# One core, four attention layers: VectorE's chains with one operation a step, layer 2 one stage ahead and in quarters, x and the output transposed in another way

## The chip, the cores and the metric

The kernel runs on one core of one Trainium2 chip. The metric is the time of one execution on the device, in microseconds; the median of three runs is given, and one further execution was taken with the hardware profiler.

## The reference, cut to what matters

```python
# x (8, 100, 128), ctx (8, 1444, 128), 16 heads of 8, all fp32
x = L0(x, ctx)         # rmsnorm of x and ctx; attention to ctx; xn + o @ wo.T + bo
x = L1(x, ctx, mask)   # attention to ctx with mask; layernorm(x + o @ Wo.T + bo) * gamma + beta
x = L2(x, ctx)         # q from x, k and v from ctx, causal over the first 100 keys:
#   att_h = layernorm(softmax(causal(Q @ K.T / sqrt(8))) @ V + x) * ln_g + ln_b
#   x = gelu(att_h @ W1.T + b1) @ W2.T + b2 + att_h
x = L3(x, ctx)         # attention to ctx, layernorm(o + x) * ln_gamma + ln_beta
```

The causal mask of layer 2 leaves each of the 100 queries only keys below 100, so that layer needs 100 of the 1444 context rows. The boolean mask of layer 1 is all false in these inputs. The kernel counts its bytes and branches on the result.

## The kernel before, in words

The long layers (0, 1 and 3) give 24 units, one a layer and batch. A unit attends 16 heads of 100 queries to 1444 keys, cut in 12 chunks of 120 or 121 keys and 4 tiles `t` of 4 heads: `NSTEP` = 48 steps. Five units are under way at a time in a software pipeline: `load`, `prep`, `top`, `exp` and `post` (class `Stage`, `stage_of`). In stage n the unit n is `exp`. Every engine's program is written as a loop over stages and, in a stage, over the 48 steps `j`; everything that isn't one of the two score products of a step hangs at a fixed step. The tables `AT`, `AT2` and `AT2_FF` name these steps. All engines run their instructions in the order of the program, and semaphores with counts join them.

In a step PE computes scores for the exponential (`exp_product`, into one of three banks `sexp`) and the same kind of scores for the maximum, 13 steps (`LEAD`) ahead, into the ring of four PSUM banks (`max_product`). ScalarE takes the exponential into `probs` (L993), VectorE folds the maximum into `mx` (L1115, L1117), and every four steps PE multiplies four `probs` tiles with the values into `acc` (L741). `grouped` (L583) splits a product into groups of 32 output columns, of which four run beside each other. All other products of the kernel also take a bank of the ring: the place in the order of uses, modulo 4, decides the bank, and PE waits at each use until the bank's previous user has been read (`await_read`). So each reader's delay reaches PE four uses later.

The rest of a long unit: keys at `k0` to `k2` (ScalarE copies each twice, L939, POOL makes the low part, L481, SP sends it to DRAM and back into `krep`), the transpose of x at `xT` (before it ScalarE copies x into `xcur`, L971), queries at `q` (ScalarE `qh` L981, VectorE `qs` L1104, POOL `qx` L519, four operations), values at `v0` to `v2` (L626, copy L950), in layer 1 the mask's bytes (L956) and their transposes at `mk0` to `mk2` (L636, copy L962), the maxima's transposes at `mt0`, `mt1` (L697) with VectorE's `mneg` (L1123), their row at `mn`. After the last step the unit is `post`: ScalarE copies `acc` to `osb` (L997), PE turns it back at `O` with products against the identity, VectorE normalises it (`output`, L1155 and L1158), PE transposes it at `OT`, ScalarE copies (L1001), PE projects at `wo`, and `projected`, `centre` (sum, centre, squares, variance, L1129 to L1134), POOL's `root` (L498) and `scale` (L1141, L1143) end it. In these functions each VectorE operation increments a semaphore (`own`) and VectorE waits for it at once, before its next instruction.

Layer 2 is short and rides on the pipeline. Its unit hangs on layer 3's unit of the same batch: its attention (`att2`) runs while that unit is `load`, its feed forward (`ff2`) while it is `prep`. In `att2`, SP brings x2 and a piece of the context (L380, L381); PE transposes x2 (`cx`), computes keys, queries and values (`kqv`); POOL expands the keys to `kbd2` (L503); PE computes the scores of four tiles (`s0` to `s3`), VectorE adds the causal mask to each (L1187) and takes the maximum of all of them (L1218, step `max`); POOL subtracts it (L510), ScalarE exponentiates (L1018, step `exp`), PE transposes (`pt0` to `pt3`), ScalarE copies (L1022), PE multiplies by the values at steps 39 and 40 (`values2`, L807), and VectorE does all of `output2` and `centre` at step 41 and `scale` at 45. In `ff2` PE transposes the result at step 1 (`at`), computes the hidden layer at step 8 (`h`), ScalarE applies Gelu (L1033, with a table load before it and one behind it), PE the second product at 13 (`w2`), and VectorE writes x for layer 3 (L1205, L1208), which `xcur` copies at step 14.

Full layer 2 work stands in seven of the nine stages from 577.72 to 1053.72 us; the first of them has `att2` alone and the last `ff2` alone. Below, the steps of a stage are told by the starts of ScalarE's exponentials: the stage from 541.09 us has step 8 at 546.12, step 16 at 553.22, step 24 at 560.23, step 36 at 569.55; that from 685.20 us has them at 691.23, 703.37, 713.04 and 725.17.

## Time and profile before

| what | us |
|---|---|
| median of three runs | 1119.56 (1119.31 to 1123.66) |
| the profiled execution's own time | 1118.69 |
| its span, first to last instruction | 1116.6 |
| PE busy | 990.3 (89%) |
| VectorE busy | 820.6 (73%) |
| ScalarE busy | 761.6 (68%) |
| POOL busy | 413.9 (37%) |
| mean granted TensorE clock | 0.962 |

Busy time counts an engine as busy while any of its instructions runs. A window row gives, for a stretch of time, its length and each engine's busy time with the number of instructions, then the granted clock as a share of 2.4 GHz. The chain of waits follows the work that ended last back through whatever released it: its rows are start, length and what ran. The rows of groups give line, engine, operation, output and inputs, shapes and count, then the busy time, the mean of one in ns, and the idle time just before them with who ended it.

### The profile page before, as it was taken

How to read it: one execution, taken by the hardware profiler on the slowest of the kernel's cores; microseconds unless marked ns; L12 is line 12 of the kernel's file. 1: busy time of each engine (PE TensorE's matmuls, PEld its weight loads, DVE VectorE, ACT ScalarE, POOL GpSimd, SP SyncE). 2: the span in 40 equal slices, each digit the busy share in tenths (PEclk: the TensorE clock that was granted, in tenths of full speed). 3: DMA queues.
4: the chain of work that ended last, by engine and by line, in shares of the span. 5: the costliest groups of instructions: out<-in, count | busy, mean ns of one | idle time of the engine just before them, and what ended most of it. 6: DMA issues, size and time to landing. Idle time of an engine off the chain costs nothing.

```text
span 1116.6 us, 46888 instructions
## 1 busy us (share of the span) xinstructions
PE 990.3 (89%) x20362; PEld 611.5 (55%) x20362; DVE 820.6 (73%) x1687; ACT 761.6 (68%) x1692; POOL 413.9 (37%) x411
## 2 busy tenths in 40 slices
PE   0579999999989999999999898989898989898996
PEld 0235555655646565656565555555555556565653
DVE  5686887788767778888887667767776777676862
ACT  1157777877867887788777666666666666667776
POOL 5865455544513432343134141414243333323100
PEclk9988999999989999999999898989998999898999
DMA  8232222322313232323232120202020202121200
GB/s 211 68 81 82 65 60 82 83 55 60 92 39 90 87 98 63 94 83 98 76 84 82 30 82 20 82 19 83 20 85 19 84 20 84 29 75 34 54 4 6
DMA packets 64533, 74.36 MB, mean 67 GB/s; under 512 B 8210, under 2 KB 59994, under 8 KB 64198
## 3 DMA queue, kind: packets, MB, share of 16 engines
q1 hardware_dynamic: 64326, 71.33, 22.7%
q8 instruction: 163, 2.67, 1.0%
q14 instruction: 44, 0.36, 0.1%
HBM read 50.35 MB, written 18.15 MB: 61 GB/s over the span
## 4 chain that ended last, share of the span: by engine, by line
PE 63%; DVE 19%; ACT 9%; issue 5%; POOL 2%; SPq 1%; DMA 1%; POOLq 0%; ACTq 0%; DVEq 0%
PE ring L583 26%; PE acc L741 14%; PE sexp L583 13%; DVE mx L1117 6%; PE ring L626 4%; DVE mneg L1123 3%; DVE mx L1115 3%; PE ring L807 2%; ACT probs L993 2%; ACT kp L939 2%; PE ring L603 1%; SPq L462 1%; DVE max L1218 1%; ACT sc L1018 1%; PE ring L697 1%
## 5 line engine op out<-in xcount | busy, mean ns | idle before, releaser
L1117 DVE TENSOR_TENSOR mx<-ring,mx 120x400 f16<-120x400 f32 (+1 forms) x1056 | 555.8, 566 | 200.2 <-PE ring L583 194.2
L993 ACT ACTIVATE probs<-sexp 120x400 f32<-120x400 f32 (+1 forms) x1152 | 539.2, 513 | 184.2 <-PE sexp L583 181.6
L583 PE MATMUL ring<-qx,krep 96*32 96x400 f16 (+2 forms) x4608 | 419.2, 350 | 38.5 <-ACT kp L939 13.5
L583 PE MATMUL sexp<-qx,krep 97*32 97x400 f16 (+2 forms) x4608 | 416.2, 345 | 11.0 <-ACT probs L993 7.4
L741 PE MATMUL acc<-probs,vx 120*18 120x200 f32 (+1 forms) x4608 | 257.9, 341 | 0.8 <-ACT probs L993 0.7
L583 PEld LDWEIGHTS ring<-qx,krep 96*32 96x32 f16 (+2 forms) x4608 | 134.0, 99 | 135.4 <-DVE mx L1117 29.2
L583 PEld LDWEIGHTS sexp<-qx,krep 97*32 97x32 f16 (+2 forms) x4608 | 133.7, 98 | 100.6 <-ACT probs L993 32.9
L741 PEld LDWEIGHTS acc<-probs,vx 120*18 120x18 f32 (+1 forms) x4608 | 133.0, 100 | 69.4 <-issue 9.1
L481 POOL TENSOR_TENSOR kp<-kf,kp 128x480 f16<-128x480 f32 (+1 forms) x72 | 79.7, 1112 | 199.6 <-ACT kp L939 199.6
L519 POOL TENSOR_TENSOR qx<-qs,headmask 96x400 f16<-96x400 f16 x96 | 80.0, 861 | 48.5 <-DVE qs L1104 48.5
L498 POOL TENSOR_TENSOR rstd<-vare,half 100x1 f32<-100x1 f32 x24 | 13.0, 541 | 220.9 <-DVE vare L1134 220.9
L492 POOL TENSOR_TENSOR ct<-ctf,ct 128x480 f16<-128x480 f32 (+1 forms) x72 | 80.6, 1120 | 5.8
L950 ACT COPY vx<-ring 120x512 f32<-120x512 f32 (+1 forms) x72 | 42.3, 587 | 51.2 <-PE ring L626 51.2
L583 PE MATMUL ring<-ct,wk 128*32 128x480 f16 (+1 forms) x864 | 60.5, 385 | 14.3 <-POOL ct L492 9.2
L490 POOL CAST ct<-ctf 128x480 f16<-128x480 f32 (+1 forms) x72 | 44.5, 619 | 63.7 <-ACT ctf L926 44.0
L626 PEld LDWEIGHTS ring<-wv,ct 128*120 128x120 f16 (+1 forms) x864 | 53.6, 133 | 24.5 <-issue 15.9
L626 PE MATMUL ring<-wv,ct 128*120 128x128 f16 (+1 forms) x864 | 63.5, 223 | 0.7 <-DVE qs L1104 0.7
L1115 DVE CAST mx<-ring 121x400 f16<-121x400 f32 x96 | 52.1, 565 | 11.6 <-PE ring L583 11.5
L503 POOL TENSOR_TENSOR kbd<-k,heads 128x1600 f32<-128x1600 f32 x8 | 22.9, 2863 | 94.7 <-ACT v L1014 94.7
L1123 DVE TENSOR_REDUCE mneg<-ring 100x8 f16<-100x968 f16 x48 | 55.4, 1156 | 0.9 <-PE ring L697 0.9
L583 PEld LDWEIGHTS ring<-ct,wk 128*32 128x32 f16 x864 | 23.4, 98 | 33.4 <-issue 20.8
L697 PE MATMUL ring<-ident,mx 121*100 121x121 f16 x384 | 31.1, 226 | 9.4 <-DVE mx L1117 9.3
(131 smaller groups left out, 950.5 us busy)
## 6 DMA issues: line engine op xcount, KB each, us to landing
krep<-kept SPq DMA_DIRECT2D x144, 120.0 KB, 2.6
ctf<-in_ctxT SPq DMA_DIRECT2D x16, 722.0 KB
kept<-kp SPq DMA_DIRECT2D x48, 240.0 KB, 2.8
krep<-kept SPq DMA_DIRECT2D x72, 121.0 KB, 2.8
kept<-kp SPq DMA_DIRECT2D x24, 242.0 KB, 2.6
nat<-in_ctx SPq DMA_DIRECT2D x8, 720.0 KB
maskexp<-maskmax SPq DMA_DIRECT2D x8, 281.2 KB, 3.4
anymask<-in_mask SPq DMA_DIRECT2D x1, 1128.1 KB, 7.2
```

What stands on the lines that cost most here:

```text
L481: pool.tensor_tensor(dst[:, 1, c0:c0 + n], src[:, c0:c0 + n], dst[:, 0, c0:c0 + n], ALU.subtract).then_inc(sem[done], 1)
L490: pool.tensor_copy(ct[:, u.par, 0, c0:c0 + n], ctf[:, c0:c0 + n]).then_inc(sem["ct_high"], 1)
L492: pool.tensor_tensor(ct[:, u.par, 1, c0:c0 + n], ctf[:, c0:c0 + n], ct[:, u.par, 0, c0:c0 + n], ALU.subtract).then_inc(sem["ct_low"], 1)
L519: last = pool.tensor_tensor(qx[0:PARTS, u.third, t, :, :], qs[:, t, :].unsqueeze(1).broadcast_to([PARTS, HT, S]), headmask16[:, :].unsquee ...
L583: last = run(out[g:g + m], w[:, g:g + m], x, **flags)
L626: last = pe.matmul(ps[0:r, D * i:D * i + D], ct[:, u.par, p, c0:c0 + r], wv16[:, w, u.L, :], start=(j == 0), stop=(j == 2))
L741: last = pe.matmul(acc[32 * q:32 * q + VW, 2 * S * side:2 * S * side + 2 * S], vx[0:r, u.par, PAIRS * c + 2 * t + p, :], probs[0:r, j % PR ...
L950: act.copy(vx[0:r, u.par, a0:a1, :].rearrange("p a (f e) -> p a f e", f=2)[:, :, :, 0:DH], bank(f"v{g}", u)[0:r, 0:2 * DH * (a1 - a0)].rea ...
L993: act.activation(probs[0:r, j % PR, :], sexp[j % SR][0:r, 0:QW], ACT.Exp).then_inc(sem["probs_ready"], 1)
L1115: op = dve.tensor_copy(dst, src)
L1117: op = dve.tensor_tensor(dst, src, dst, ALU.max)
L1123: dve.tensor_reduce(mneg[:, 8 * i:8 * i + 8], bank(f"mt{i}", u)[0:S, :].bitcast(F16).rearrange("s (h n) -> s h n", h=8)[:, :, 0:chunk(0)[1 ...
```

## The change

- `own` no longer waits; `settled` does, and it stands ahead of the next operation of the chain. `output`, `projected`, `centre`, `scale`, `output2` and `feed_forward2` get a `part` and do one operation in each step, behind that step's maximum.
- Layer 2 hangs one stage earlier: `att2` on the new place `ahead` (unit n + 4), `ff2` on `load`. Of `output2`, parts 0 and 1 fall at steps 45 and 46 of the `att2` stage, parts 2 and 3 at steps 2 and 3 of the `ff2` stage, `centre` at 4 to 7, `scale` at 13 and 14, `at` at 18, `h` at 23, `w2` at 29.
- Maximum, subtraction and exponential of layer 2 are cut in four, one for each tile of heads.
- `xcur` and `x2` go: PE reads x for its transposes out of `xall`, and waits itself for x. SP no longer issues the copy to `x2`.
- The output's return (`O`) and layer 2's `pt0` to `pt3` use PE's transpose with the whole tile in one instruction, in the place of products in groups of 32 columns.
- Where the mask is all false, PE fills the mask's banks with one product for four chunks; the transposes stay in the branch with a mask. The bytes' copy is cut in three (steps 24, 26, 28).
- POOL's `root` of layer 2 and layer 3 stand ahead of `spread`, that of layer 1 behind it.

The semaphore counts that follow from this (`max2_ready`, `less2_ready`, `exp2_ready` 4, `cx2_in` 16, `mask_copied` 3) and the removed functions' text are cut out of the diff.

```diff
-AT = {"ct0": 0, "ct1": 3, "ct2": 6, "O": 7, "k0": 9, "OT": 11, "k1": 12, "wo": 14, "k2": 15, "xT": 17, "q": 19,
-      "v0": 22, "v1": 24, "v2": 26, "mk0": 28, "mk1": 30, "mk2": 32, "mt0": 36, "mt1": 37, "mn": 41}
-
-AT2 = {"cx": 4, "kqv": 10, "s0": 16, "s1": 18, "s2": 20, "s3": 21, "max": 22, "exp": 28, "pt0": 30, "pt1": 32,
-       "pt2": 34, "pt3": 36, "o": 40, "scale": 45}
-AT2_FF = {"at": 1, "h": 8, "w2": 13}
+AT = {"ct0": 0, "ct1": 3, "ct2": 6, "O": 7, "k0": 9, "k1": 12, "OT": 13, "k2": 15, "wo": 16, "xT": 17, "q": 19,
+      "v0": 22, "v1": 24, "v2": 26, "mk0": 28, "mk1": 30, "mk2": 32, "scale": 30, "mt0": 36, "mt1": 37, "mn": 41}
+
+AT2 = {"cx": 4, "kqv": 7, "s0": 17, "s1": 19, "s2": 21, "s3": 23, "e0": 27, "e1": 28, "e2": 29, "e3": 30,
+       "pt0": 31, "pt1": 33, "pt2": 34, "pt3": 35, "o": 43, "out": 45}
+AT2_FF = {"out": 0, "scale": 13, "at": 18, "h": 23, "w2": 29}
...
-                if j == AT2["o"] - 1:
+                if j == AT2["o"]:
...
-            def __init__(self, load=None, prep=None, top=None, exp=None, post=None):
+            def __init__(self, ahead=None, load=None, prep=None, top=None, exp=None, post=None):
                 self.load, self.prep, self.top, self.exp, self.post = load, prep, top, exp, post
                 self.att2, self.ff2 = [Unit(2, u.batch) if u is not None and u.L == 3 else None
-                                       for u in (load, prep)]
+                                       for u in (ahead, load)]
...
-            return Stage(unit(n + 3), unit(n + 2), unit(n + 1), unit(n), unit(n - 1))
+            return Stage(unit(n + 4) if n >= 0 else None, unit(n + 3), unit(n + 2), unit(n + 1), unit(n), unit(n - 1))
...
-                sp.wait_ge(*at("x_next", Unit(1, u.batch), 1))
                 sp.wait_ge(*at("kqv2_filled", u, 0))
-                sp.dma_start(x2[:, :], u.rows_of(xall)).then_inc(sem["cx2_in"], 16)
                 sp.dma_start(cx2[:, 0, :], ctxT_in[u.batch, :, 0:S]).then_inc(sem["cx2_in"], 16)
...
-            def less_maximum(u):
-
-                pool.wait_ge(*at("max2_ready", u, 1))
-                pool.tensor_tensor(sc2[:, :, :], sc2[:, :, :], max2[:, :].unsqueeze(2).broadcast_to([S, H, S]), ALU.add
+            def less_maximum(u, t):
+
+                h = slice(HT * t, HT * t + HT)
+                pool.wait_ge(*at("max2_ready", u, t + 1))
+                pool.tensor_tensor(sc2[:, h, :], sc2[:, h, :], max2[:, h].unsqueeze(2).broadcast_to([S, HT, S]), ALU.add
                                    ).then_inc(sem["less2_ready"], 1)
...
-                if s.post is not None and s.post.L:
+                if s.ff2 is not None:
+                    root(s.ff2)
+                if s.post is not None and s.post.L == 3:
                     root(s.post)
                 if s.load is not None and s.load.L == 0:
                     squares(s.load)
                 if s.prep is not None:
                     spread(s.prep, s.post)
+                if s.post is not None and s.post.L == 1:
+                    root(s.post)
                 if s.load is not None and s.load.L == 0:
                     normalise(s.load)
                 if s.att2 is not None:
-                    less_maximum(s.att2)
-                    root(s.att2)
+                    for t in range(T):
+                        less_maximum(s.att2, t)
...
-            def mask(u, g):
-
-                if g == 0:
-                    pe.wait_ge(*at("mask_copied", u, 1))
+            def mask(u, g, masks):
+
+                pe.wait_ge(*at("mask_copied", u, g + 1))
                 ps = begin(f"mk{g}", u)
-                for i, c in enumerate(GROUPS[g]):
-                    last = pe.transpose(ps[0:ROWS[c], :].bitcast(BF16)[:, S * i:S * i + S],
-                                        maskb[:, COL[c]:COL[c] + ROWS[c]], identb[0:S, 0:S])
+                if masks:
+                    for i, c in enumerate(GROUPS[g]):
+                        last = pe.transpose(ps[0:ROWS[c], :].bitcast(BF16)[:, S * i:S * i + S],
+                                            maskb[:, COL[c]:COL[c] + ROWS[c]], identb[0:S, 0:S])
+                else:
+                    c = GROUPS[g][0]
+                    last = grouped(pe.matmul, ps[0:ROWS[c], 0:2 * S].rearrange("p (i s) -> p i s", i=2),
+                                   maskb[:, COL[c]:COL[c] + ROWS[c]], identb[0:S, 0:S].unsqueeze(1).broadcast_to([S, 2, S]),
+                                   start=True, stop=True)
                 last.then_inc(sem["mk_filled"], 1)
             def inputs(u):
-                pe.wait_ge(*at("x_copied", u, 1))
+                if u is UNITS[0]:
+                    pe.wait_ge(sem["x_ready"], 1)
+                if u.L == 1:
+                    pe.wait_ge(*at("x_next", Unit(0, u.batch), 1))
+                if u.L == 3:
+                    pe.wait_ge(*at("x2_next", Unit(2, u.batch), 1))
                 ps = begin("xT", u)
-                grouped(pe.matmul, ps[:, 0:S], xcur[:, :], ident[0:S, 0:S], start=True, stop=True).then_inc(sem["xT_filled"], 1)
+                grouped(pe.matmul, ps[:, 0:S], u.rows_of(xall), ident[0:S, 0:S], start=True, stop=True).then_inc(sem["xT_filled"], 1)
...
-                    last = grouped(pe.matmul, ps[0:S, 128 * t:128 * t + 128], osb[:, S * t:S * t + S], ident[:, :], start=True,
-                                   stop=True)
+                    last = pe.transpose(ps[0:S, 128 * t:128 * t + 128], osb[:, S * t:S * t + S], ident[:, :])
...
-                pe.wait_ge(*at("cx2_in", u, 32))
+                pe.wait_ge(*at("x_next", Unit(1, u.batch), 1))
                 ps = begin("cx2", u)
-                grouped(pe.matmul, ps[:, 0:S], x2[:, :], ident[0:S, 0:S], start=True, stop=True).then_inc(sem["cx2_filled"], 1)
+                grouped(pe.matmul, ps[:, 0:S], u.rows_of(xall), ident[0:S, 0:S], start=True, stop=True).then_inc(sem["cx2_filled"], 1)
             def keys_queries_values2(u):
                 pe.wait_ge(*at("cx2_read", u, 1))
+                pe.wait_ge(*at("cx2_in", u, 16))
...
-                if t == 0:
-                    pe.wait_ge(*at("exp2_ready", u, 1))
+                pe.wait_ge(*at("exp2_ready", u, t + 1))
                 ps = begin(f"pt2{t}", u)
                 for h in range(HT):
-                    last = grouped(pe.matmul, ps[0:S, S * h:S * h + S], sc2[:, HT * t + h, :], ident[0:S, 0:S], start=True,
-                                   stop=True)
+                    last = pe.transpose(ps[0:S, S * h:S * h + S], sc2[:, HT * t + h, :], ident[0:S, 0:S])
...
-                        if j == AT2["o"] - 1 + t // 2:
+                        if j == AT2["o"] + t // 2:
...
-            def mask_bytes(u):
-                act.wait_ge(*at("mask_loaded", u, 16))
-                act.copy(maskb[:, :], mask8[:, :]).then_inc(sem["mask_copied"], 1)
+            def mask_bytes(u, g):
+
+                _, c0, n, _ = groups()[g]
+                if g == 0:
+                    act.wait_ge(*at("mask_loaded", u, 16))
+                act.copy(maskb[:, c0:c0 + n], mask8[:, c0:c0 + n]).then_inc(sem["mask_copied"], 1)
...
-                    if j == AT2["exp"]:
-                        act.wait_ge(*at("less2_ready", u, 1))
-                        act.activation(sc2[:, :, :], sc2[:, :, :], ACT.Exp).then_inc(sem["exp2_ready"], 1)
                     for t in range(T):
+                        if j == AT2[f"e{t}"]:
+                            h = slice(HT * t, HT * t + HT)
+                            act.wait_ge(*at("less2_ready", u, t + 1))
+                            act.activation(sc2[:, h, :], sc2[:, h, :], ACT.Exp).then_inc(sem["exp2_ready"], 1)
...
-                counted[name] = counted.get(name, 0) + 1
-                assert counted[name] <= PER[name][u.L]
+                k = (name, u.L, u.batch)
+                counted[k] = counted.get(k, 0) + 1
+                assert counted[k] <= PER[name][u.L]
                 op.then_inc(sem[name], 1)
-                dve.wait_ge(*at(name, u, counted[name]))
+
+            def settled(name, u):
+
+                dve.wait_ge(*at(name, u, counted[name, u.L, u.batch]))
...
+            def centre(u, src, ready, part):
+                settled(ready if part == 0 else own_name, u)
+                if part == 0:
+                    own(own_name, u, dve.tensor_reduce(mv[:, k, 0:1], src, AX, ALU.add))
+                if part == 1:
+                    own(own_name, u, dve.scalar_tensor_tensor(out=xn[:, k, :], in0=mv[:, k, 0:1].broadcast_to([S, D]),
+                                                              scalar=-1.0 / D, in1=src, op0=ALU.mult, op1=ALU.add))
+                if part == 2:
+                    own(own_name, u, dve.tensor_tensor_reduce(squared[:, k, :], xn[:, k, :], xn[:, k, :], 1.0, 0.0, ALU.mult,
+                                                              ALU.add, mv[:, k, 1:2]))
+                if part == 3:
+                    dve.tensor_scalar(vare[:, k:k + 1], mv[:, k, 1:2], 1.0 / D, EPS[u.L], ALU.mult, ALU.add
+                                      ).then_inc(sem[done], 1)
+
...
+            def output(u, part):
+                if part == 0:
+                    dve.wait_ge(*at("o_filled", u, 1))
+                    for f in range(2):
+                        op = dve.reciprocal(sums[:, f], o[:, f, :, :, (DH + 1) * f + DH])
+                    own("own_o", u, op)
+                if part == 1:
+                    settled("own_o", u)
+                    for f in range(2):
+                        op = dve.tensor_tensor(to[:, f], o[:, f, :, :, (DH + 1) * f:(DH + 1) * f + DH],
+                                               sums[:, f].unsqueeze(3).broadcast_to([S, 2, 4, DH]), ALU.mult)
+                    op.then_inc(sem["o_read"], 1)
+                if part == 2 and u.L == 1:
+                    dve.wait_ge(*at("o_read", u, 1))
+                    dve.tensor_tensor(oatt[:, 0, :], oatt[:, 0, :], rows[:, ROW["bv1"], :], ALU.add).then_inc(sem["o_normal"], 1)
+                if part == 2 and u.L == 3:
+                    dve.wait_ge(*at("o_read", u, 1))
+                    own("own_o", u, dve.tensor_tensor(y[:, 0, :], oatt[:, 0, :], rows[:, ROW["bv3"], :], ALU.add))
+                if part == 3 and u.L == 3:
+                    settled("own_o", u)
+                    own("own_o", u, dve.tensor_tensor(y[:, 0, :], y[:, 0, :], residual(u), ALU.add))
...
+                u = s.att2
+                if u is not None:
+                            causal2(u, t)
+                        if j == AT2[f"s{t}"] + 1:
+                            maximum2(u, t)
+                    for part in range(2):
+                        if j == AT2["out"] + part:
+                            output2(u, part)
+                u = s.ff2
+                if u is not None:
+                    for part in range(4):
+                        if part > 1 and j == AT2_FF["out"] + part:
+                            output2(u, part)
+                        if j == AT2_FF["out"] + 4 + part:
+                            centre(u, y[:, 1, :], "own_2", part)
+                    for part in range(2):
+                        if j == AT2_FF["scale"] + part:
+                            scale(u, att2[:, :], "att2_ready", part)
+                        if j == AT2_FF["w2"] + 1 + part:
+                            feed_forward2(u, part)
+                    u = s.post
+                    if u is not None:
+                        for part in range(4):
+                            if j == AT["O"] + 1 + part:
+                                output(u, part)
+                            if u.L == 3 and j == AT["O"] + 5 + part:
+                                centre(u, y[:, 0, :], "own_o", part)
+                            if u.L == 1 and j == AT["wo"] + 3 + part:
+                                centre(u, y[:, 0, :], "own_y", part)
+                        for part in range(2):
+                            if u.L < 3 and j == AT["wo"] + 1 + part:
+                                projected(u, part)
+                            if u.L == 1 and j == AT["scale"] + part:
+                                scale(u, residual(u), "x_next", part)
+                            if u.L == 3 and j == AT["scale"] + part:
+                                if part == 1:
+                                    dve.wait_ge(*at("out_sent", u, 0))
+                                scale(u, outsb[:, :], "out_ready", part)
```

## Rows read from the trace of the kernel before

**Rows 1.** Windows of a stage without and one with layer 2, five each.

```profile
541.09:546.12 5.03, 4.94 (x128) 3.21 (x124) 4.27 (x9) 4.12 (x10) 0.00 (x0) 1.00 0.58 143
546.12:553.22 7.10, 6.98 (x164) 4.16 (x157) 5.41 (x15) 6.35 (x15) 2.21 (x2) 1.00 0.16 53
553.22:560.23 7.01, 6.33 (x143) 4.17 (x135) 5.83 (x15) 5.04 (x13) 3.46 (x5) 1.00 0.55 151
560.23:569.55 9.32, 9.32 (x184) 5.66 (x180) 7.05 (x15) 8.54 (x19) 6.12 (x8) 1.00 0.33 104
569.55:577.72 8.17, 7.94 (x169) 4.64 (x165) 8.10 (x15) 5.59 (x14) 0.43 (x1) 1.00 0.07 15
685.20:691.23 6.03, 5.50 (x152) 3.68 (x147) 5.48 (x11) 4.58 (x12) 2.03 (x3) 1.00 0.25 67
691.23:703.37 12.14, 9.35 (x248) 6.33 (x244) 6.67 (x17) 10.59 (x24) 5.02 (x3) 1.00 0.01 3
703.37:713.04 9.67, 9.34 (x175) 5.01 (x173) 8.22 (x20) 5.45 (x13) 4.93 (x7) 1.00 0.62 195
713.04:725.17 12.13, 10.63 (x269) 7.10 (x265) 8.19 (x15) 8.86 (x19) 2.89 (x2) 1.00 0.12 33
725.17:740.22 15.05, 14.29 (x229) 9.48 (x229) 10.62 (x24) 6.34 (x15) 3.10 (x5) 0.77 0.04 8
```

**Rows 2.** Windows of an early stage and of the nine stages with layer 2.

```profile
239.66:277.80 38.14, 35.83 (x765) 22.10 (x757) 29.91 (x61) 28.38 (x66) 19.98 (x19) 1.00 0.26 71
577.72:1053.72 476.00, 429.17 (x9040) 275.24 (x9036) 343.89 (x725) 315.54 (x695) 154.06 (x144) 0.94 0.19 54
```

**Rows 3.** Timeline from 730 to 737 us, PE's values2 and ends of VectorE's chain.

```profile
730.88 2.27 PE L807 MATMUL ring<-v,pT 100*100 100x9 f32 x16
...
734.48 0.24 DVE L1194 RECIPROCAL osum<-ring 100x16 f32<-100x16 f32 x1
...
736.72 0.15 DVE L1134 TENSOR_SCALAR vare<-mv 100x1 f32<-100x1 f32 x1
```

**Rows 4.** Chain of waits in the stage without layer 2.

```profile
545.04 1.05 PE ring L583 x36
...
550.18 0.17 PE sexp L583 x4
...
550.87 0.68 PE acc L741 x16
...
564.30 0.35 PE ring L636 x4
```

**Rows 5.** Groups by line and form, whole execution.

```profile
L993 ACT ACTIVATE probs<-sexp 120x400 f32<-120x400 f32 x768 | 356.3, 511 | 141.4 <-PE sexp L583 140.4
...
L1033 ACT ACT_TABLE_LOAD x8 | 10.3, 1283 | 0.1
L993 ACT ACT_TABLE_LOAD x8 | 10.3, 1283 | 0.1
...
L1033 ACT ACTIVATE hT<-ring,cols 128x100 f32<-128x100 f32 x32 | 8.4, 344 | 0.1
...
L971 ACT COPY xcur<-xall 100x128 f32<-100x128 f32 x24 | 7.5, 311 | 7.6 <-DVE xall L1208 7.6
...
L1218 DVE TENSOR_REDUCE max<-sc 100x16 f32<-100x1600 f32 x8 | 14.4, 1805 | 0.0
...
L519 POOL TENSOR_TENSOR qx<-qs,headmask 96x400 f16<-96x400 f16 x96 | 80.0, 861 | 48.5 <-DVE qs L1104 48.5
...
L510 POOL TENSOR_TENSOR sc<-sc,max 100x1600 f32<-100x1600 f32 x8 | 22.9, 2861 | 15.7 <-DVE max L1218 15.7
```

**Rows 6.** Timeline, PE's weight loads of the context's transposes.

```profile
124.86 0.41 PEld L603 LDWEIGHTS ring<-ident,nat 121*128 121x128 f32 x4 [0.33 <-issue]
```

**Rows 7.** Chain of waits in two stages with layer 2.

```profile
617.75 1.51 PE ring L807 x16
...
706.28 0.67 PE ring L583 x8
```

147 lines of the change are left out of this document (52 added, 95 removed), and 4 rows, old and new, of the table PER.

## The prediction

> **What bounds the kernel now.** The windows of two whole stages come first, because the kernel is a pipeline of equal stages and a mean over the run hides that they cost differently. The stage from 541.09 us has no layer 2 in it. Its five windows add up to 5.03 + 7.10 + 7.01 + 9.32 + 8.17 = 36.63 us, and PE is busy almost all the time (4.94 of 5.03, 9.32 of 9.32) [rows 1]. The stage from 685.20 us has both halves of layer 2: 6.03 + 12.14 + 9.67 + 12.13 + 15.05 = 55.02 us, and there PE stands idle for 2.8 us in the second window and 1.5 in the fourth [rows 1]. The nine stages with some of layer 2 take 476.0 us together, at a mean granted clock of 0.94 [rows 2].
>
> The clock matters in one window only: the last of the layer 2 stage has 0.77 granted where the same window without layer 2 has 1.00 [rows 1]. A share of 0.77 means that the lower level, 1.2 GHz, held for 46% of 15.05 us, 6.9 us. What PE did just before and in it: 16 small products of values2, 2.27 us for 8 heads (two records each), then a wait for VectorE, whose chain for layer 2's output runs from 734.48 to 736.87, 2.4 us without one maximum between [rows 3].
>
> The chain of waits in a stage without layer 2 names PE almost throughout: 0.17 us for the four column groups of one score product, 0.68 for four steps' values, 0.88 for the return of the output (1.05 less one product of 0.17), with short parts on VectorE and ScalarE [rows 4]. So a step costs PE 0.17 + 0.17 + 0.68/4 = 0.51 us, ScalarE's exponential 356.3/768 = 0.46 us [rows 5]: PE sets the pace, and ScalarE is next wherever it gets anything else to do.
>
> **The change part by part, in a full layer 2 stage.** I go through the same five windows (steps 0-7, 8-15, 16-23, 24-35, 36-47) and add to the stage without layer 2 what the new positions bring. Prices not in a row of their own: a small product of 100 or 128 columns (cx, at, the output's two) 0.2 us, a quarter of the 0.88 for four of 128 columns [rows 4]; the group kqv 0.5.
>
> Steps 0-7: 5.03, plus cx 0.2 and kqv 0.5, less 0.44 from the output's transposes. Those take 0.1 us each: four weight loads of the context's transposes run in 0.41 us [rows 6], against 0.22 for each of four now. That gives 5.3; the first layer norm operations add four times about 0.2 us on VectorE, one a step, and I take 5.6. The wait for att2 in the old step 1 goes, since att2 is now written at steps 13-14 and read at 18.
>
> Steps 8-15: 7.10. kqv now sits beside O, so that k0's bank is the one O holds, and O is given back one maximum later than now, since reciprocal and product stand in two steps: PE waits some 0.4 us for it. The copy xcur, 0.31 us of ScalarE [rows 5], goes from among the copies of the keys, where ScalarE is full, and wo leaves to step 16. I take 7.5, 4.6 less than the 12.14 of before. What leaves is the hidden layer's block: two table loads of 1.28 us and four Gelus of 0.34, 3.6 us of ScalarE [rows 5], w2, and the wait xall, xcur, xT behind it.
>
> Steps 16-23: 7.01, plus four score products of 0.67, as one stands in the chain at 706.28 [rows 7], the hidden product 0.7, at 0.2, wo 0.2, less 0.3 for xcur: 10.5. VectorE has 8 maxima of about 0.48, qs, four times the causal mask 0.48 and three quarter maxima (1.81 for the whole, so about 0.45 each) [rows 5], some 9.0: it stays under PE. Before 9.67.
>
> Steps 24-35: ScalarE sets this window. It has 12 exponentials of 0.46 (5.6), the Gelu block 3.6, which comes at the end of step 23, two copies of values (512 columns at the same rate) 1.1, four quarter exponentials and four copies pT, all of 400 columns like an exponential and so 0.46 each, 3.7: 14.0 [rows 5]. PE has 12 steps of 0.51, values 1.7, w2 0.9, and 16 transposes at 0.1 in the place of 16 products of 0.17, 10.4: these save 1.1 us on an engine that doesn't bound here, so I cost them at nothing; if ScalarE did less, they would show. Before 12.13, without the block.
>
> Steps 36-47: 8.17, of which VectorE sets the part with the two mneg reductions; values2 adds twice 1.5, what it takes at full clock [rows 7], and ScalarE gets rid of its lag in the same place: -0.8. That is 10.4. Its output chain is now four operations over two stages, one per step. The slow clock: I keep one short piece, 3.4 us at the lower level (half of the 6.9 above, since the wait behind values2 goes and values2 itself stays), which costs half of it, 1.7: 12.1. Before 15.05.
>
> Sum 5.6 + 7.5 + 10.5 + 14.0 + 12.1 = 49.7 against 55.02.
>
> **Over the run.** From 541.09 to 1053.72 stand one plain stage of 36.63 and the nine of 476.0, 512.6 us [rows 1, 2]. Layer 2 now starts one stage earlier and ends one earlier, so the same ten stages hold eight full ones' worth and two plain ones: 8 x 49.7 + 2 x 35.4 = 468.4, where 35.4 is 36.63 less some 1.2 for the mask, which only layer 1's preparation has. The first two of them also hold the mask's six copies (three of bytes, three out of PSUM, by 0.46 some 2.8 us) in ScalarE's full window; I put them at 2 us a stage: 472.4. Gain 40.2.
>
> The other stages: xcur off ScalarE's path, about 0.25 in 13 stages, 3.3. The output's transposes, 0.44 in 15 stages, halved because the bank is returned one maximum later, 3.2. VectorE's drains: the nine records of the chain above take 0.27 us each while each waits for the one before [rows 3]; between maxima, which overlap by 0.08, I put one at 0.2, so that a chain gives 0.6 to 0.9; I take 0.8 for layer 3's four free-standing chains and 0.4 for three of layer 1: 4.4. The mask's transposes, three times 0.35 us [rows 4], against three groups of about 0.1, 0.6 a stage in 6 stages (ScalarE is close behind PE there): 3.6. Together 14.5. POOL gets four quarter subtractions for one of 2.86 [rows 5], hidden behind its own idle time; layer 2's expansion of the keys starts three steps earlier there and is done by step 12, five ahead of the first score product; layer 2's rstd now stands ahead of the spreading of qx and its input is ready at step 7. SP loses the copy x2 and its wait for x_next, no queue of it being late.
>
> The profiled execution took 1118.69 us (median of the runs 1119.56, 0.1% above). 1118.7 - 40.2 - 14.5 = 1064, and I say **1065 us**.
>
> **A rule against it.** The return of the output and pT2 become PE transposes. The transposes of the context, 12 in each early stage, stand in the trace under full clock: 1.00 is granted in the whole stage from 239.66 us on, which holds 12 of them [rows 2]. The Trainium skill (TensorE: Matmul & The Clock Gate, Part 4: PE-mode transpose) says that transposes do not count as activity for the clock as products do. By it the clock would fall more often than in my sum. That is the slower rival.
>
> **Rivals.**
> 1. *Clock falls at the transposes* (ends slower). Place: O at step 7 in 24 stages and pT2 in 8. Price: the one low piece seen is 6.9 us long and costs 3.4; 32 of them 109 us: 1174. It decides from 18 pieces on (61 us, what would bring 1065 over 1125). Against it: transposes are only 0.4 us long at O, between products. Chance 0.06.
> 2. *Layer 2's quarters wait on POOL.* POOL spreads qx in four operations of 0.86, then rstd, then four quarters of about 0.72 (2.86/4): 6.9 us from step 20 on [rows 5], and ScalarE waits in order at steps 27-30. If step 27 comes sooner, each full stage loses up to 3 us: 1065 + 24 = 1089. For: ScalarE's queue stands still meanwhile. Against: steps 20-26 take about 10 us by the sum above. Chance 0.15.
> 3. *It pays more.* If no low clock remains (1.7 x 8) and ScalarE's block at step 23 lies beside the values' products (2 us x 8), 30 less: 1035. Chance 0.14.
> 4. *The stalls only move*: a full stage stays near 55, the others gain under 5 us: 1114 to 1118. For: PE busy is 49.1 of the 55.02 now [rows 1], and little work is removed. Chance 0.05.
>
> **How the numbers follow.** Forecast 0.60, rivals 0.06, 0.15, 0.14, 0.05. Half a percent, 5.6 us, is about what a measurement of this kernel can tell from no change. Faster by more than that is the forecast and rivals 2 and 3: 0.89; within it rival 4: 0.05; slower 0.06. The unknowns of the sum: ScalarE's window (14.0, or 12 if the block is half hidden, or 15.5 if not at all and v waits too), +12 to -16; the clock +14 to -14 over eight stages; the small gains 5 to 22 instead of 14.5. The range 1034 to 1096 takes rivals 2 and 3 in.
>
> **What would show it.** Layer 2 stages of about 50 us, starting one stage earlier, the last one before the end plain; the old 12.1 us window of steps 8-15 near 7.5; ScalarE busy nearly all of steps 24-35 and PE idle there; no row xcur; the output's transposes at 0.4 us in all. The granted clock of the last window near 0.85 to 0.9. Wrong would be: a layer 2 stage of 53 or more, a wait of sc for less_maximum over 1 us, or a clock under 1.00 in stages without layer 2.

## The result, and the profile after

The changed kernel is a little slower, not faster: median 1130.70 us (1129.36 to 1142.28, five executions) against 1119.56 (1117.58 to 1123.66) for the kernel before, ratio 1.0135, 95% interval 1.008 to 1.0189 (the quotient of the two medians is 1.010). The prediction was 1065. Three executions took 1129.4 to 1130.7 us and two 1139.6 and 1142.3; the profiled one took 1139.57, so the trace below shows the upper end of that spread.

The page of the kernel after, span, busy times and the clock line:

```profile
span 1137.7 us, 43833 instructions
...
PE 995.3 (87%) x18794; PEld 586.6 (52%) x18794; DVE 809.5 (71%) x1711; ACT 764.1 (67%) x1708; POOL 418.3 (37%) x435
...
PEclk9988999999989999999988989899988888989999
```

No engine is busy for more than 5 us longer: PE's 995 us stand against 990 before, at a mean clock of 0.947 against 0.962. So what was added is waiting, with a lower clock beside it. The windows say where. The first row holds the ten stages that the prediction summed. The next five are a full layer 2 stage cut at steps 8, 16, 24 and 36, and the last five are a stage without layer 2.

```profile
546.06:1076.90 530.84, 473.64 (x8620) 282.62 (x8616) 360.38 (x814) 346.46 (x780) 170.18 (x182) 0.92 0.19 53
...
767.56:774.11 6.55, 6.55 (x148) 4.08 (x140) 5.68 (x17) 4.71 (x13) 0.00 (x0) 0.91 0.23 59
774.11:782.17 8.06, 6.55 (x140) 3.61 (x132) 3.80 (x11) 6.42 (x16) 5.09 (x3) 1.00 0.10 33
782.17:800.32 18.15, 14.01 (x263) 8.51 (x267) 12.80 (x31) 9.53 (x20) 8.29 (x11) 0.91 0.30 91
800.32:809.91 9.59, 9.48 (x183) 5.57 (x172) 6.89 (x14) 9.19 (x23) 5.58 (x7) 1.00 0.15 41
809.91:822.40 12.49, 12.27 (x201) 7.92 (x197) 8.33 (x16) 6.02 (x14) 0.00 (x0) 0.90 0.03 7
...
470.73:475.63 4.90, 4.90 (x108) 2.73 (x104) 4.56 (x9) 4.12 (x10) 0.00 (x0) 1.00 0.63 164
475.63:482.87 7.24, 6.80 (x156) 3.84 (x152) 4.96 (x13) 6.27 (x14) 2.22 (x2) 1.00 0.12 38
482.87:490.34 7.47, 6.58 (x151) 4.51 (x143) 5.50 (x14) 5.22 (x13) 2.96 (x4) 1.00 0.53 145
490.34:500.15 9.81, 8.93 (x184) 5.12 (x180) 7.93 (x19) 8.68 (x21) 7.10 (x9) 1.00 0.28 94
500.15:508.32 8.17, 7.94 (x169) 4.60 (x165) 8.10 (x15) 5.71 (x14) 0.00 (x0) 1.00 0.02 5
```

The ten stages take 530.8 us where 512.6 stood before [rows 1, 2] and 472.4 was predicted. Against the five windows of before [rows 1] the full stage did what was forecast in its second window (8.06 for 12.14, predicted 7.5) and in its last (12.49 for 15.05, predicted 12.1), and more in the fourth (9.59 for 12.13, predicted 14.0). The third window took it all back: 18.15 us for 9.67, predicted 10.5. PE, busy in all but 0.3 of 9.67 us before, now stands idle there for 4.1 us. The stage without layer 2 is longer by 0.96 us, where the prediction had it shorter.

The timeline of all engines in one such third window, another stage; in square brackets the idle time before a row and what ended it:

```profile
672.65 0.50 ACT L996 ACTIVATE probs<-sexp 120x400 f32<-120x400 f32 x1
673.04 0.66 ACT L948 ACTIVATE kp<-ring,cols 128x480 f16<-128x480 f32 x1
673.78 1.09 POOL L477 TENSOR_TENSOR kp<-kf,kp 128x480 f16<-128x480 f32 x1 [1.56 <-ACT kp L948]
674.83 0.55 POOL L494 TENSOR_TENSOR rstd<-vare,half 100x1 f32<-100x1 f32 x1
675.41 0.35 DVE L1155 SCALAR_TENSOR_TENSOR xn<-xn,rstd,rows 100x128 f32<-100x128 f32 x1 [5.08 <-POOL rstd L494]
...
676.40 0.50 PE L584 MATMUL ring<-wo,oT 128*32 128x128 f32 x8 [4.01 <-DVE mx L1125]
...
677.33 0.50 ACT L996 ACTIVATE probs<-sexp 120x400 f32<-120x400 f32 x1 [3.63 <-PE sexp L584]
```

Read it from the bottom. ScalarE has no scores for 3.6 us because PE makes none; PE waits 4.0 us for a maximum that would give back a bank of the ring; VectorE has not taken that maximum because the instruction ahead of it in its queue is layer 2's `scale`, which has waited 5.08 us for `rstd`. POOL makes `rstd` in 0.55 us, but behind the low part of the third key group (L477), for which ScalarE has first to copy the keys (L948). `scale` stands at step 13; the third keys' copy comes at step 16. VectorE therefore waits at step 13 for something of step 16, and ScalarE and PE stop while it does.

The chain of waits of the kernel after shows the same loop in a third stage (start, us, what ran):

```profile
782.41 0.50 ACT probs L996
782.90 0.56 ACT kp L948
...
783.53 1.09 POOL kp L477
784.62 0.52 POOL rstd L494
...
785.17 0.35 DVE xn L1155
785.52 0.49 DVE mx L1125
...
786.15 0.65 PE ring L584 x6
```

In the list of waits this is one line (us in total, times, longest). The kernel before has 1.4 us in the same place.

```profile
DVE xn L1155 <- POOL rstd L494: 38.6, 10, 5.1
```

### The profile page after: what moved, and what is told of

Same layout as the page of the kernel before. It is cut to its first block, busy times and chain, and to the rows that moved or that the text cites. A ratio compares the mean times of both kernels' runs of the same rounds, so it can differ in the third digit from the quotient of the medians.

```text
span 1137.7 us, 43833 instructions
## 1 busy us (share of the span) xinstructions
PE 995.3 (87%) x18794; PEld 586.6 (52%) x18794; DVE 809.5 (71%) x1711; ACT 764.1 (67%) x1708; POOL 418.3 (37%) x435
## 3 DMA queue, kind: packets, MB, share of 16 engines
HBM read 50.35 MB, written 18.15 MB: 60 GB/s over the span
## 4 chain that ended last, share of the span: by engine, by line
PE 62%; DVE 19%; ACT 9%; issue 6%; POOL 3%; SPq 1%; DMA 0%; POOLq 0%; ACTq 0%; DVEq 0%
PE ring L584 24%; PE acc L752 14%; PE sexp L584 13%; DVE mx L1125 6%; DVE mneg L1131 4%; PE ring L627 4%; DVE mx L1123 3%; ACT probs L996 3%; PE ring L816 2%; ACT kp L948 2%; PE ring L806 1%; PE ring L604 1%; SPq L458 1%; PE ring L763 1%; DVE ssq L1100 1%
## 5 line engine op out<-in xcount | busy, mean ns | idle before, releaser
L1125 DVE TENSOR_TENSOR mx<-ring,mx 120x400 f16<-120x400 f32 (+1 forms) x1056 | 565.1, 567 | 198.3 <-PE ring L584 192.2
L752 PE MATMUL acc<-probs,vx 120*18 120x200 f32 (+1 forms) x4608 | 262.7, 345 | 0.8 <-ACT probs L996 0.7
L752 PEld LDWEIGHTS acc<-probs,vx 120*18 120x18 f32 (+1 forms) x4608 | 137.2, 102 | 72.9 <-issue 11.2
L477 POOL TENSOR_TENSOR kp<-kf,kp 128x480 f16<-128x480 f32 (+1 forms) x72 | 79.7, 1107 | 236.6 <-ACT kp L948 236.6
L584 PE MATMUL ring<-ct,wk 128*32 128x480 f16 (+1 forms) x864 | 59.0, 379 | 23.5 <-DVE oatt L1177 10.5
L948 ACT ACTIVATE kf<-ring,cols 128x480 f32<-128x480 f32 (+1 forms) x48 | 31.8, 662 | 18.0 <-PE ring L584 16.6
```

The costliest lines, as they stand in the source:

```text
L477: pool.tensor_tensor(dst[:, 1, c0:c0 + n], src[:, c0:c0 + n], dst[:, 0, c0:c0 + n], ALU.subtract).then_inc(sem[done], 1)
L584: last = run(out[g:g + m], w[:, g:g + m], x, **flags)
L752: last = pe.matmul(acc[32 * q:32 * q + VW, 2 * S * side:2 * S * side + 2 * S], vx[0:r, u.par, PAIRS * c + 2 * t + p, :], probs[0:r, j % PR ...
L948: op = act.activation(dst, src, ACT.Identity, bias=cols[:, bk:bk + 1]) if u.L else act.copy(dst, src)
L1125: op = dve.tensor_tensor(dst, src, dst, ALU.max)
```

## The experiments

### The suspected wait, taken away, halved and moved

`r1_root_first`: POOL's order alone is changed; the root of layer 2 goes ahead of what waits for the keys.

```diff
+                if s.ff2 is not None:
+                    root(s.ff2)
                 if s.att2 is not None:
                     spread2(s.att2)
                 if s.prep is not None:
                     for g in range(3):
                         low_part(s.prep, g, kf, kp, "k_read", "k_lo")
-                if s.ff2 is not None:
-                    root(s.ff2)
```

> The changed kernel with one edit: POOL's root for layer 2 ahead of the expansion of layer 2's keys and the three low parts of the keys, so that scale at step 13 has its rstd early. Theory A (the wait of VectorE for rstd at step 13, behind POOL's low part that waits for the key copy of step 16, is what cost the change its gain): the wait of 4.2 to 5.1 us is gone in eight stages, and the lower clock that followed it; full layer 2 stages fall from 55 to 58 us to about 50, the whole from 1131 to about 1088. Theory B (the clock falls at the transposes, or the stall only moves to another reader of the ring): the full stages stay at 55 or more, the whole over 1120.

Measured: 1090.00 us (1088.06 to 1091.91), ratio 0.974 (0.9703 to 0.9777). Forty us of the changed kernel's time hang on the place of eight instructions of 0.55 us. Windows of this kernel, the ten stages and a full layer 2 stage:

```profile
546.92:1025.40 478.48, 447.12 (x8616) 271.54 (x8612) 359.58 (x814) 343.86 (x780) 171.01 (x182) 0.97 0.21 59
...
753.91:760.65 6.74, 6.74 (x148) 4.18 (x140) 5.77 (x17) 4.70 (x13) 0.46 (x1) 0.88 0.22 57
760.65:768.71 8.06, 6.58 (x148) 3.92 (x144) 5.32 (x15) 6.42 (x16) 5.21 (x4) 1.00 0.10 33
768.71:782.27 13.56, 12.50 (x265) 7.73 (x259) 11.37 (x27) 9.42 (x20) 7.80 (x10) 1.00 0.41 121
782.27:791.86 9.59, 9.48 (x180) 5.57 (x172) 6.89 (x14) 9.19 (x23) 5.57 (x7) 1.00 0.18 43
791.86:803.62 11.76, 11.26 (x201) 7.39 (x197) 8.18 (x15) 6.10 (x14) 0.00 (x0) 1.00 0.03 6
```

The third window is 13.56 instead of 18.15, at full clock; the first two and the fourth, whose work did not change, stay within 0.2 us. The ten stages fall from 530.8 to 478.5 us, 52 for 38.6 - 1.3 = 37 us of waiting taken away. The rest goes with the clock: PE is busy for 26 us less in them with the same work, and the mean clock there rises from 0.92 to 0.97. The two traces are an execution near the upper end of the one kernel and the shortest of the other; the medians lie 41 us apart.

`r2_scale_late`: the other end of the same wait. POOL's order stays as in the change; VectorE's `scale` comes five steps later.

```diff
-AT2_FF = {"out": 0, "scale": 13, "at": 18, "h": 23, "w2": 29}
+AT2_FF = {"out": 0, "scale": 18, "at": 21, "h": 23, "w2": 29}
```

> The changed kernel with POOL's order left as it is and layer 2's scale moved from steps 13 and 14 to 18 and 19, its transpose (at) from 18 to 21. Theory A: the operand is there when VectorE comes to it, so the same gain as with the root moved, 1085 to 1095. Theory B: no gain, over 1120. If the root alone helped and this doesn't, it was POOL's order and not VectorE's wait.

Measured: 1101.88 us, ratio 0.984 (0.9805 to 0.9875), above the 1085 to 1095 expected. The wait goes here too (2.0 us in 3 times), so it is the order of the two queues against each other and not POOL's work. The 12 us more than in r1 are in the layer 2 stages: the six inner full ones take 51.1 to 51.4 us instead of 48.7 to 49.8, 11.2 us together. Of these 8.3 us are in steps 21 to 23, into which the transpose and the hidden product are now packed, and 4.2 in steps 36 to 47, each of which now has 2.9 to 3.4 us at the lower clock; steps 16 to 20 are 1.1 us shorter.

`r10_root_second`: a middle dose. The root stands behind the second low part and ahead of the third.

```diff
-                    for g in range(3):
+                    for g in range(2):
                         low_part(s.prep, g, kf, kp, "k_read", "k_lo")
                 if s.ff2 is not None:
                     root(s.ff2)
+                if s.prep is not None:
+                    low_part(s.prep, 2, kf, kp, "k_read", "k_lo")
```

> The changed kernel with the root behind the second low part (key copies of steps 12 and 13) and ahead of the third (step 16). Theory A (the loss is the time that VectorE waits for it at step 13): the wait is short, about 1 us in place of 4 to 5, and PE's ring hides most of it; 1090 to 1100, near the kernel with the root first. If the loss came from the place of the root beside others on POOL, or from the clock alone, it would be near 1130.

Measured: 1111.74 us (1106.24 to 1114.10), ratio 0.9928 (0.9902 to 0.9955). In this kernel's list of waits:

```profile
DVE xn L1157 <- POOL rstd L494: 17.7, 10, 2.4
```

The order is as expected, but the size is missed by 12 us or more. Span against waiting in the three profiles: 1137.7 at 38.6 us, 1104.5 at 17.7, 1086.3 at 1.3, so that a us of waiting goes with 1.1 to 1.6 us of span. The medians (1130.7, 1111.7, 1090.0) give 0.9 to 1.3; the profiled execution of r10 was its fastest. I had taken the second low part to be done in time; its wait is half of the third's, not near zero.

### The transposes

`r3_before_transposes`: the kernel before, with only the two new kinds of transpose (output at `O`, `pt0` to `pt3`).

```diff
-                    last = grouped(pe.matmul, ps[0:S, 128 * t:128 * t + 128], osb[:, S * t:S * t + S], ident[:, :], start=True,
-                                   stop=True)
+                    last = pe.transpose(ps[0:S, 128 * t:128 * t + 128], osb[:, S * t:S * t + S], ident[:, :])
...
-                    last = grouped(pe.matmul, ps[0:S, S * h:S * h + S], sc2[:, HT * t + h, :], ident[0:S, 0:S], start=True,
-                                   stop=True)
+                    last = pe.transpose(ps[0:S, S * h:S * h + S], sc2[:, HT * t + h, :], ident[0:S, 0:S])
```

> The kernel before with the output's return and layer 2's four quarters by PE transposes, nothing else. Theory A (transposes cost 0.1 us in the place of 0.22 and 0.17, and the clock does not mind): 5 to 15 us faster than the kernel before, low clock no more than the 87 us of before in all. Theory B (transposes do not count as activity): more time at the lower clock, after step 7 of the stages too, and no gain or a loss.

Measured: 1109.97 us, ratio 0.9915 (0.9889 to 0.994), mean clock 0.957 against 0.962. In this kernel's chain the output's return is

```profile
473.56 0.57 PE ring L752 x4
```

where 1.05 stood before [rows 4], of which 0.17 is a score product, so 0.57 for 0.88. That is 0.14 for each of the four; the prediction had 0.1. So the transposes pay 9.5 us even though the clock is granted a little less: the low stretches add up to 98 us, 87 before.

`r12_products_back` asks the same at the other end: r9 below, with products in place of the transposes (the diff above backwards).

> The kernel r9_best with products against the identity in the place of the transposes, at O and in layer 2. If the transposes are worth what they were in the kernel before (10 us in all), 1083. If ScalarE bounds layer 2's transposes here as the prediction took, half of that, 1078.

Measured: 1080.98 us, ratio 0.9659 (0.963 to 0.9687), against 0.9584 (0.956 to 0.9608) for r9: 8 us slower without the transposes, between the 5 and the 10 expected. The mean clock over the executions is 0.972 to 0.980 here and 0.966 to 0.977 in r9, so the transposes have, if anything, the lower clock in both pairs and the shorter time in both. The Trainium skill (TensorE: Matmul & The Clock Gate, Part 4: PE-mode transpose) says that such transposes do not count as activity for the clock. The two pairs don't contradict that; it doesn't decide the time here.

### The small terms

`r6_before_no_xcur`: the kernel before without ScalarE's copy of x; PE transposes it where it lies.

```diff
-                pe.wait_ge(*at("x_copied", u, 1))
...
-                grouped(pe.matmul, ps[:, 0:S], xcur[:, :], ident[0:S, 0:S], start=True, stop=True).then_inc(sem["xT_filled"], 1)
+                grouped(pe.matmul, ps[:, 0:S], u.rows_of(xall), ident[0:S, 0:S], start=True, stop=True).then_inc(sem["xT_filled"], 1)
...
-                    if s.prep is not None and j == AT["xT"] - 3:
-                        input_copy(s.prep)
```

> The kernel before without the copy xcur: PE waits for x itself and transposes it out of xall; x2 is left as it is. What the prediction took: 0.25 us in nearly all of 24 stages, 1113 us, with step 14 of a stage shorter. Rival: PE bounds those steps and ScalarE's copy was hidden, no change, 1118 to 1120.

Measured: 1118.20 us, ratio 1.0009 (0.9991 to 1.0027). Nothing. Step 14 falls from 0.57 to 0.38 us and step 15 rises from 1.18 to 1.36: ScalarE was not what these steps waited for.

`r4_root_wo14`: r1 with the output's transpose and projection back at their old distance.

```diff
-AT = {"ct0": 0, "ct1": 3, "ct2": 6, "O": 7, "k0": 9, "k1": 12, "OT": 13, "k2": 15, "wo": 16, "xT": 17, "q": 19,
+AT = {"ct0": 0, "ct1": 3, "ct2": 6, "O": 7, "k0": 9, "OT": 11, "k1": 12, "wo": 14, "k2": 15, "xT": 17, "q": 19,
```

> The kernel with the root ahead, and in addition OT and wo back at steps 11 and 14. Theory A2 (in layer 1's stages the projection two steps later puts VectorE's chain at steps 19 to 22 beside qs, and PE waits at the values' bank): stages of layer 1 fall from 37.6 to 37.1 us or less, 0.5 us in each of eight stages, the whole 4 to 8 us under the kernel with the root alone. Rival: the mask's copies alone make those stages longer, and this changes nothing.

Measured: 1085.14 us, ratio 0.9703 (0.9658 to 0.9747). The interval overlaps r1's, so by the times alone the 5 us are not shown; the five stages without layer 2 from 360 us on are each 0.3 to 0.7 us shorter (36.75 to 37.14 for 37.06 to 37.78).

`r5_mask_back`: r4 with the mask part undone: bytes copied at once, transposed in every case.

```diff
-            def mask_bytes(u, g):
+            def mask_bytes(u):
...
-                act.copy(maskb[:, c0:c0 + n], mask8[:, c0:c0 + n]).then_inc(sem["mask_copied"], 1)
+                act.copy(maskb[:, :], mask8[:, :]).then_inc(sem["mask_copied"], 1)
...
-                if masks:
+                if True:
```

> The kernel with root ahead, OT at 11 and wo at 14 (1085 us), and the mask's part undone: twelve transposes again and the bytes copied whole at step 25. Theory A (ScalarE sets steps 24 to 35 of layer 1's stages, so the copies cut in three, one of them ahead of the second values' copy, cost more than the transposes give back): stages of layer 1 fall from 37.0 to 36.5 us or less, 3 to 5 us less in all. Rival (what the prediction took: transposes on PE's path, 0.6 us a stage): those stages grow to 37.5, 4 us more in all.

Measured: 1080.23 us, ratio 0.9664 (0.9639 to 0.969). This part of the change was predicted to give 3.6 us and costs about 5. The intervals of r4 and r5 overlap in part, but r7 and r9 below are a second pair that differs in this edit alone, 1078.36 (0.9611 to 0.9689) and 1072.91 us (0.956 to 0.9608), again 5 us. PE is relieved about as predicted: the one product leaves 0.09 us from its start to PE's next product, the four transposes 0.35. It brings nothing, since ScalarE is close behind. Steps 24 to 35 of a stage without layer 2, in r7 and in r9:

```profile
483.73:493.02 9.29, 8.86 (x184) 5.13 (x180) 7.27 (x15) 8.66 (x21) 6.98 (x9) 1.00 0.34 110
485.53:494.79 9.26, 9.26 (x184) 5.71 (x180) 7.28 (x15) 8.52 (x19) 6.99 (x9) 1.00 0.35 114
```

PE has 0.4 us less to do in the first and stands idle for it. The loss is larger where the masks' copies meet layer 2's quarters. Steps 24 to 35 of the first such stage, in r4:

```profile
566.78:581.57 14.79, 12.67 (x204) 6.76 (x196) 8.72 (x16) 11.92 (x28) 8.27 (x10) 0.88 0.11 27
```

and in r5:

```profile
564.16:576.72 12.56, 11.89 (x204) 6.74 (x196) 8.70 (x16) 11.55 (x26) 8.29 (x10) 1.00 0.12 31
```

PE has 204 instructions in both: 12 transposes in r5, and in r4 three products in four column groups each, which is again 12. ScalarE has two copies more in r4; over the run the bytes copied in thirds take it 14.6 us (24 copies), copied whole 11.2 (8 copies). The clock, 0.88 against 1.00, has its part in this window. So the part loads ScalarE where ScalarE is nearly full. How the 5 us divide among the stages stays open: the two stages in which both meet are together 0.7 us longer in r4 than in r5 and 4.0 in r7 than in r9, with low stretches in different places.

`r7_o_one_step`: r4 with reciprocal and product of the output in one step, so that `O`'s bank is given back before the next maximum.

```diff
-                            if j == AT["O"] + 1 + part:
+                            if j == AT["O"] + 1 + max(part - 1, 0):
```

> The kernel of 1085 us with output's reciprocal and product in one step again, one waiting for the other as before, all other chains with one operation a step. Theory A (the bank of O comes back one maximum later when they are apart, which costs PE 0.3 us at step 10 of every stage): 5 to 8 us faster than 1085. Rival (the wait inside the chain costs what it costs in VectorE's time): same or slower.

Measured: 1078.36 us, ratio 0.965 (0.9611 to 0.9689). Steps 8 to 15 of a stage without layer 2, in r4:

```profile
473.98:481.45 7.47, 7.03 (x164) 4.04 (x157) 5.21 (x14) 6.29 (x14) 2.23 (x2) 1.00 0.11 35
```

and in r7:

```profile
469.62:476.73 7.11, 6.98 (x164) 4.05 (x157) 5.21 (x14) 6.16 (x14) 2.22 (x2) 1.00 0.13 40
```

0.36 us in each stage, near the 0.4 that the prediction put down for the later bank. The interval overlaps r4's; r9 against r5 is the same edit, 7.3 us with intervals apart.

`r11_whole_chains`: r9 with `projected`, `centre`, `scale` and `feed_forward2` whole again, as in the kernel before; `output2` stays split.

```diff
-                        if j == AT2_FF["scale"] + part:
+                        if j == AT2_FF["scale"]:
...
-                        if j == AT2_FF["w2"] + 1 + part:
+                        if j == AT2_FF["w2"] + 1:
```

(and six lines of the same kind).

> The kernel r9_best with all of VectorE's chains whole in one step again (projected, centre, scale, the feed forward's end), at the step of their first part. What the prediction took: a chain gives 0.6 to 0.9 us of VectorE's time when it is spread, half of that on the path: 5 to 12 us slower than r9_best. Rival: VectorE has room behind PE in those steps and nothing changes (within 3 us).

Measured: 1086.50 us, ratio 0.9699 (0.9671 to 0.9726) against r9's 0.9584. One operation a step is worth 13.6 us, more than the 5 to 12 expected, and nearly all in layer 2 stages: of the 12.1 us between the two profiled spans 11.6 are in the ten stages, and the five stages ahead of them differ by at most 0.4 us each. Steps 24 to 35 and 36 to 47 of a full stage, r11:

```profile
769.77:780.49 10.72, 9.57 (x175) 5.50 (x172) 6.94 (x14) 9.41 (x23) 4.96 (x6) 1.00 0.14 36
780.49:793.42 12.93, 12.71 (x201) 7.99 (x197) 8.26 (x15) 5.88 (x14) 0.00 (x0) 0.87 0.04 7
```

and r9:

```profile
764.12:773.70 9.58, 9.35 (x174) 5.50 (x172) 6.10 (x14) 9.17 (x23) 4.96 (x6) 1.00 0.15 40
773.70:785.47 11.77, 11.27 (x201) 7.38 (x197) 8.18 (x15) 6.09 (x14) 0.00 (x0) 1.00 0.03 8
```

Over the six inner full stages it is 6.9 us in steps 24 to 35 and 1.9 in steps 36 to 47, where r11 has 3.4 us at the lower clock in every one and r9 has low stretches in four. The 1.1 us of the first window come from a bank. At step 30 the `scale` of the unit in `post` and the end of the feed forward meet. In r9 the operation that gives back `w2`'s bank (`y`, L1233) starts 0.44 us behind the first operation of `scale`, in r11 it stands behind the whole of it and starts 1.62 us behind, and PE waits for it:

```profile
776.33 0.35 PE L584 MATMUL ring<-qx,krep 96*32 96x400 f16 x4 [0.71 <-DVE y L1233]
```

PE's waits for this operation are 5.2 us in 7 times in r11; r9 has none.

### A miss, and the version that beats both

`r8_kqv10`: r4 with layer 2's keys, queries and values away from `O`.

```diff
-AT2 = {"cx": 4, "kqv": 7, "s0": 17, "s1": 19, "s2": 21, "s3": 23, "e0": 27, "e1": 28, "e2": 29, "e3": 30,
+AT2 = {"cx": 4, "kqv": 10, "s0": 17, "s1": 19, "s2": 21, "s3": 23, "e0": 27, "e1": 28, "e2": 29, "e3": 30,
```

> The kernel of 1085 us with layer 2's keys, queries and values at step 10 as before, no longer beside O at step 7. Theory A (O, kqv and k0 follow each other in the ring of four banks, so that PE waits for two readers at steps 7 and 9, 2.0 and 2.4 us where they were 1.0 and 1.3): 1 us less in each of eight stages, 1077. Rival: the wait moves to step 11 or the scores at 17, same time.

Measured: 1088.62 us (1084.58 to 1103.05), ratio 0.9721 (0.9691 to 0.9752): no gain over r4. The profiled execution took 1103.05 us, so its last window, granted 0.81, says little of the others:

```profile
841.29:855.11 13.82, 13.60 (x201) 8.71 (x197) 8.41 (x16) 6.14 (x14) 0.00 (x0) 0.81 0.03 6
```

Steps 4 to 11 did get shorter by 0.8 us in every full stage of this trace, and steps 44 to 47 longer by 1.4 in the mean. Why there is no gain stays open.

`r9_best`: r4 with the edits of r5 and r7 together.

> Root ahead, OT at 11 and wo at 14, mask's part undone, output's reciprocal and product in one step: the two gains of 5 and 7 us lie at different steps (24 to 35 and 10), so if they add up this is 1085 - 5 - 7 = 1073. If the one only uncovers what the other hid, 1078.

Measured: 1072.91 us (1072.43 to 1075.35), ratio 0.9584 (0.956 to 0.9608), 4.2% under the kernel before and 5.1% under the changed one. Its stages without layer 2 take 36.44 us, 0.2 less than before.

## Why the prediction was wrong

**The step that failed** is the sentence on POOL: "layer 2's rstd now stands ahead of the spreading of qx and its input is ready at step 7". Both halves are true, and the question was a third one, what stands ahead of the root in POOL's queue. In the changed kernel POOL makes it in step 16 or 17 of the eight stages, for an operation of step 13; in r1 mostly in step 7. The program shows it (the lines around the edit of r1): `low_part` three times, the last fed by a key copy of step 16, while the table `AT2_FF` puts `scale` at 13. Costed, it would have read: eight waits of 4.2 to 5.1 us, 37 us, and something for the clock. This is not rival 2 (POOL's quarters against ScalarE's exponentials), which did not occur: ScalarE waits for POOL nowhere in the changed kernel's list of waits.

The profiled execution is 75.6 us above the 1064 of the sum: 530.8 - 472.4 = 58.4 in the ten stages, and 17.4 in the others, which got 2.9 us longer (606.9 for 604.0) instead of 14.5 shorter. The median is 66.7 above.

**The ten stages.** r1 gives back 52.4 of the 58.4. With the wait gone, the full stage is 49.71 us in the windows above, predicted 49.7. That is right in sum only. The Gelu block, which I put into steps 24 to 35, falls in the window before. Moved there, my terms give 14.1 and 10.4, and the windows are 13.56 and 9.59. In the second of these PE is busy for 9.48 us and ScalarE for 9.19, so it is not ScalarE that sets it. Steps 0 to 15 take 1.7 us more than the 5.6 + 7.5 predicted. The last, 12.1, is 11.76, but at full clock, and without the 1.7 for the clock it was put at 10.4. The remaining 6 us are at the ends: the six inner full stages take 296.1 us for 6 x 49.7 = 298.2, the other four 182.4 for 174.2. Half of these 8.2 are in the second (55.9 for 51.7), half in the first and the ninth, each with one half of layer 2's work, which I had counted as one full and one plain stage (91.2 for 87.1). In the first two the mask's copies meet layer 2's quarters.

**The small terms, 14.5 us together, are the second failure.** In r1, without the stall, the other stages take 607.8 us, 18 more than predicted, and all four terms are wrong in size or sign. xcur: 3.3 predicted, nothing measured (r6); the copy was taken for ScalarE's bound, but the steps waited for PE. The mask: 3.6 predicted, about 5 lost (r5). The output's transposes: 0.44 us a stage before halving, and 0.13 to 0.19 measured in stages without layer 2 at full clock (r3, r12), though the bank is not late in these pairs. Both kinds together give 9.5 (r3) or 8 (r12) over the run, most of it in the layer 2 stages, where I had costed pT2 at nothing. The chains: 4.4 predicted outside layer 2 stages, some 2 measured there, and nearly all of the 13.6 (r11) inside, at a bank that I had not looked at. The output's reader split over two steps loses 0.36 us a stage (r7); I had priced it in layer 2 stages and let it only halve a gain in the others. `OT` and `wo` two steps later, which I costed at nothing, lose 0.3 to 0.7 us a stage (r4).

**The plain stage shows the same without any layer 2.** It is 37.59 us against 36.63 [rows 1]: 0.14 in steps 8 to 15, 0.46 in 16 to 23, 0.49 in 24 to 35. In r9 all of it is gone. r9 differs from r1 by the three edits of r4, r5 and r7 only.

**Rival 1**, the clock at the transposes, was the one on the right side and is wrong in mechanism: the low stretches did grow, from 87 to 122 us, but in r1, with all the transposes in it, they are 60. They followed the stall. Rival 3 did not come about. Rival 4 named the sign that did appear, a full stage near 55 us (54.84 in the windows above, up to 59.3), but put it down to PE having as much to do as before; with the stall gone the stage is 49.7.

## What to carry to other kernels

When an operation moves to an earlier step, look up its producer and write down everything that stands ahead of that producer in its own in-order queue, with the latest step from which any of it is fed: the operation can't run before that step, and the waiting engine stops all behind it. Of chains between long operations, ask first where the operation stands that gives back a bank: split from its own chain it came one maximum late (r7), behind another chain held together it came 1.2 us late (r11). A copy taken from an engine that is merely busy is worth what the profile's releaser says of that step, often nothing.

## What the hardware showed that was not expected

A stall can cost more than its length. 37 us of VectorE waiting in the changed kernel went with 51 us of span in the profiled executions and 41 us in the medians. PE pauses for 3.7 to 4.0 us in each of the eight stages, and at the end of each of these pauses the granted clock falls to half for 3.4 or 6.8 us; four score groups of 400 columns then take 0.57 to 0.61 us instead of 0.35 (timeline from 676.6 us). Low stretches also stand where there is no such pause, mostly from steps 36 to 47 of a stage on.

A kernel with fewer low stretches isn't always the faster one: r9 has 75 us of them in its profile and r1 60, with r9 13.7 us faster in span.
